# Row sums of a fused attention kernel on the matmul engine, two working PSUM banks in place of three, and a new order of work

## Chip, cores and metric

One Trainium2 chip, all 8 cores. Each core handles one batch element with the same program and shares nothing with the others. The metric is the device time in microseconds of the slowest core. A program on this chip varies from core to core, mainly with the clock that its matmul engine (TensorE, PE in the profile) is granted.

## What is computed

Two transformer layers on x (224 tokens of 512 channels, fp32) with a context of 750 tokens. The first is a PixArt-like block, the second a DiT-like one; both have 16 heads of 32. Cut to what matters here:

```python
def block(x, cond, context):
    x = x + gate * attn(rope(q(adaln(x))), rope(k(adaln(x))), v(adaln(x))) @ wo     # self: p = 0, 3
    x = x + attn(q(norm(x)), k(context), v(context)) @ wo_c                         # cross: p = 1, 4
    x = x + gate * gelu(adaln(x) @ w1 + b1) @ w2                                     # FFN: p = 2, 5
    return x

def attn(q, k, v):
    w = softmax(q @ k.T * scale)
    return w @ v
```

Rope belongs to the first layer only, the gates to the second, and the context is normalised in the second layer.

## The kernel before

**Work and stages.** Six phases `p` = 0 to 5 follow each other: self attention, cross attention, FFN, twice. The projections keep fp32 accuracy with three passes over operands split in a high and a low fp32r part (`three_passes`): `hi = round(x)` on ScalarE (ACT), `lo = x - hi` on VectorE (DVE) or GpSimd (POOL). 160 weight chunks of 128x512 come by DMA through 5 raw buffers (`raw`); `LO_ENGINES` says for each chunk whether POOL or DVE does the subtraction. 16 chunks of the context's weights have their own 3 raw buffers (`craw`).

**Attention.** It goes by groups of 4 heads (`HG`), 4 groups for each phase. For a group: project (`f`), split (`h`), spread the heads over stacked rows (`k`), compute the row maxima of the scores (`m`: a matmul into one of two `ps_max` banks and a reduction on DVE), put the maximum in two bf16 parts into rows 96 and 97 of the stacked query (`t`: four transposing matmuls of `mhl` into a working bank, then a copy on ACT), so that the score matmul (`s`, two `ps_s` banks) gives the score less its maximum; ACT takes the exponent into `pt`, which holds two tiles. In a self phase a group has one tile of 2 x 112 keys, in a cross phase three tiles of 2 x 125 keys. `a` multiplies a tile of `pt` with the values, four heads side by side in four column strips of 32 of PE, into `ps_o`.

**Row sums before.** The first two tiles of a cross group are added up on POOL into `es` (event `e`, lines 1221 to 1226: three additions of 125x896). Event `z` (line 798) then multiplies `es` and the last tile with ones, in the same four strips, into `ps_sum`, which shares a bank with `ps_o`. A self group has no `e`; its `z` takes the tile straight. `o` on DVE waits for `z` and the last `a`, takes the reciprocal (line 994) and multiplies; `d` splits the result; `y` projects it. The exponent of a tile two later waits for `a` and for `e` or `z`.

**PSUM.** Eight banks: 3 working (`wk`), 2 `ps_max`, 2 `ps_s`, 1 for `ps_o` and `ps_sum`. The working banks go round in program order over `x`, `ctx`, `f`, `fc`, `k`, `t`, `v`, `vc`, `gate` and `y` (`v` and `y` take two), and PE waits until the last holder of a bank has been read out (`bank_free`).

**Order.** Every engine runs through one list of events written out by hand, `ORDER`, a letter each (`LETTERS`), and does its part of each event in that order. So a wait holds up all that is behind it on that engine: on PE, ACT, DVE and POOL, and on SP, which issues all DMAs (the weight loads at `w` and `cw`, with `RAW` and `CRAW` chunks of lead). Work on the context for a phase (`X` transposes, `K` keys, `V` values) is strewn into earlier phases.

Of the kernel before, what the change touches and what calls it, by code (L numbers as in the profile page):

```python
# [20 lines left out]
ALU = mybir.AluOpType  # L21
# [25 lines left out]
CRAW, CSLOTS = 3, 5  # L47
KSLOTS = 3
WORK_BANKS, MAX_BANKS = 3, 2
# [44 lines left out]
def ctx_stream():  # L94
    return [c for layer in range(2) for c in
            [("fc", layer, 0)] + [("vc", layer, k) for k in range(KT)] + [("fc", layer, g) for g in range(1, NG)]]
# [17 lines left out]
               vc="V", ln="l", nrm="n", x="x", rb="b", f="f", h="h", k="k", v="v", m="m", t="t", s="s", a="a", e="e", z="z", o="o",  # L114
# [4 lines left out]
lXXXnCCwlnXXXCwwwwTwCXXCVVwwWwxxwKKffCwHKhhVfHZKwwwwwVkkkhfHkHZfwwhfwmmVkkhwVCmmtwwkwwfmKwssCCmvwwwtKHKsLkhfHskkmhkatwWm  # L119
mkZzmthowwssKwwtdsswCmmkkkakHsszmmtstsodmmssHZaztssoazdyowwwwwwdyrrllnnwxxwwwwfwWLhffkmkmmmmCCmmmhftkLmmsskmmmmmmSmmmmtm  # L120
mhssmmessssemmaammsstmmwssLkmmhwwwamkmmmmsCmmmtszmmossmmsssseammsswsskmmktmmatmmmessmsmdsmazoessmmsseamtmsmsssdmmamasstz
sssssseeoaABssassadzoywwwwdyrlwrlnwwnxxXXXbuwwuwXuwDXXwuwDwwwuuDDDwwwwwwuuwwDwuuwwKwwwDuHXXwwwDuDwwwKCDDwwwwDuwwuuwwuDDH
DwwwDrKKlrnlWnxxwwwwfhfhfwkkhkwwwfwmkhkmfwfkkkmtmhhfmmfssttwwmvwwwwmZsskkkkghsstmmwwwawwsVmmhzoskkkkttmmasmmzdsssttoWssb
azLdwwHssodVwwazodHZyyrlrlVVnnbxxwLVfhfwwkwwhVmmkkmCCmmmmmKHmmtKHmssmZfmmkfmmwwwKhhHmmtKmssmmmessmmssemmasLsmmssmmHZkkmm
tammstmsmmmssmmammzeossssemmLassmmtsskmmdaammktmmssmmmssmmzosestmssemasmmssmasmmsdastzosssessasseasssgadzoydyrrllnnxxuww
wwwuuuwwDDDwwwuuwwwDwuwuDDwwuuDwwuDwwwwDwuwDuwwDDwuwuuDbDDDrr
# [3 lines left out]
LO_ENGINES = """  # L130
PPVPPPPVPPVPPVPVPVPVPVPPPPVPVPPVPPVVVVVPVVVVPVPVPPVVPPPVPPPPVVPVVVPVVVVPPPPPPVVPVVPPVPVVVVVVVPPVVVPPPPVVVVPVVVVV
"""


CTX_LO_ENGINES = "PPVPVPPPPPPPPPPP"


def events_by_kind():
# [18 lines left out]
        e=[e for e in ctx_tiles if e[0] in cross and e[2] < CT // 2 - 1], z=groups, o=groups, d=groups,  # L157
        y=[(p, part) for p in attention for part in range(2)], r=tiles, u=slices, dn=slices)
    return {kind: [(kind,) + e for e in es] for kind, es in rest.items()}

# [6 lines left out]


def lo_on_pool(chunk):
    return "".join(LO_ENGINES.split())[SPLIT.index(chunk)] == "P"  # L170


def ctx_lo_on_pool(i):
    return CTX_LO_ENGINES[i] == "P"


class Signals:
# [5 lines left out]
    def __init__(self, nc, ctx):  # L183
# [47 lines left out]
        self.fc_lo = new("fc_lo")  # L231
# [14 lines left out]
        self.e_added = new("e_added")  # L246
        self.sum_full = new("sum_full")
# [4 lines left out]
        self.a_lo = new("a_lo")  # L252
# [25 lines left out]
def counts(e):  # L278

    kind = e[0]  # L280
    if kind == "w":
        c = MAIN[e[1]]
        if c[0] in ("mod", "gate"):
            return dict(mod_done=1)
        return {"w_hi": 1, "w_lo_pool" if lo_on_pool(c) else "w_lo_dve": 1}
    if kind == "cw":
        return {"c_hi": 1, "c_lo_pool" if ctx_lo_on_pool(e[1]) else "c_lo_dve": 1}
    if kind in ("f", "h", "fc", "hc", "rb", "y", "r", "o", "m", "x"):
        p = e[1]
        layer = p if kind in ("fc", "hc") else p // 3  # L290
# [15 lines left out]
    if kind == "x":  # L306
        return {"x_full": 1, "x_mod": 2, "x_hi": 2, ("x_lo_pool", "x_lo_dve")[e[2]]: 2}
    if kind == "o":
# [49 lines left out]
def program(nc, io):  # L358
    with ExitStack() as ctx:
# [59 lines left out]
        mx, mx2, mhl = sb("mx", [TP, HG, TT]), sb("mx2", [TP, HG, TT, 2]), sb("mhl", [TP, HG, TT, 2], BF16)  # L419
        rec, af = xm[:, 2, :], xm[:, 3, :]  # L420
        es = xa_all.rearrange("p t d -> p (t d)")[:, 0:HG * N].rearrange("p (h n) -> p h n", h=HG)
# [10 lines left out]
        ps_o_all = psum("ps_o", [P, 512])  # L432
        ps_o, ps_sum = ps_o_all[:, 0:N], ps_o_all[:, N:2 * N]
# [107 lines left out]
        def _(sp):  # L541
# [29 lines left out]
            for e in events:  # L571
# [34 lines left out]
        def _(pe):  # L606
# [707 lines left out]
```

## Time and profile before

| What | Value |
|---|---|
| Time, median of 3 runs | 512.68 us (511.56 to 513.81) |
| The profiled execution's own time | 513.85 us |
| Span of its slowest core (core 4) | 511.4 us |
| Spans of all cores | 499.4 to 511.4 us |
| Mean granted PE clock | 0.908 (core 4) to 0.936 (core 2) |
| PE busy | 434.3 us, 85% of the span |
| DVE, ACT, POOL busy | 363.5, 269.5, 193.5 us |

The span runs from a core's first instruction to its last. "Busy" of PE is the union of overlapping matmuls; the granted clock is the share of 2.4 GHz, with 0.5 for 1.2 GHz. A chain of waits names, for each moment, the work that the end hung on.

### The profile page before, as it was taken

The page shows a single profiled execution, that of the slowest core. Times are in us where ns is not written, and L with a number is a line of the kernel's source. Part 1 is how long each engine was busy: PE and PEld are TensorE (multiplying, and loading weights), DVE is VectorE, ACT ScalarE, POOL GpSimd, SP SyncE. Part 2 cuts the span into 40 slices and gives each one's busy share as a digit, 9 for nine tenths or more (in the row PEclk, how much of TensorE's full clock was granted, in tenths as well). Part 3 has the DMA queues.
Part 4 walks back from the last instruction along what each step waited for, and adds up shares of the span by engine and source line. Part 5 has one row for each costly group of instructions (what it writes and reads, how often), then busy time and mean ns, then how long its engine had stood idle before and what let it go on. Part 6 is the DMA issues. An engine that isn't in the chain of part 4 may idle for free.

```text
span 511.4 us, 8754 instructions; the slowest of 8 cores (499.4 to 511.4 us)
## 1 busy us (share of the span) xinstructions
PE 434.3 (85%) x3056; PEld 342.1 (67%) x3056; DVE 363.5 (71%) x748; ACT 269.5 (53%) x548; POOL 193.5 (38%) x175
## 2 busy tenths in 40 slices
PE   1189899888588889867999989999989999859996
PEld 1169788755465565536898778757878665549884
DVE  0669899885988677688776758685667787465555
ACT  8224453772226565525666478672546655517762
POOL 2405542342311675644216641025443554522430
PEclk9989899986676799986999989989989898978999
DMA  7774655743493160022777625595265440004651
GB/s 187 219 199 135 178 146 190 205 128 100 125 232 74 50 165 3 2 81 81 208 211 238 166 89 142 183 191 127 63 166 139 135 93 1 3 1 109 222 182 36
DMA packets 33410, 66.51 MB, mean 130 GB/s; under 512 B 3690, under 2 KB 3690, under 8 KB 33368
## 3 DMA queue, kind: packets, MB, share of 16 engines
q1 hardware_dynamic: 33368, 65.97, 46.7%
q8 instruction: 25, 0.41, 0.4%
q14 instruction: 17, 0.14, 0.1%
HBM read 59.35 MB, written 6.60 MB: 129 GB/s over the span
## 4 chain that ended last, share of the span: by engine, by line
PE 60%; DVE 20%; issue 5%; ACT 5%; POOL 4%; DMA 3%; SPq 1%; DVEq 0%; ACTq 0%; POOLq 0%
PE wk L64 6%; PE ps_s L761 6%; PE wk L65 6%; PE wk L66 6%; PE ps_o L780 5%; PE ps_max L731 5%; PE ps_o L798 3%; DVE sb_raw L845 3%; PE wk L663 3%; ACT sb_pt L1134 3%; DMA sb_res<-x 2%; PE ps_max L64 2%; PE ps_max L65 2%; PE ps_max L66 2%; DVE sb_w_lo_parts L850 2%
## 5 line engine op out<-in xcount | busy, mean ns | idle before, releaser
L1191 POOL TENSOR_TENSOR sb_w_lo_parts<-sb_raw,sb_w_hi_parts 128x512 fp32r<-128x512 f32 x54 | 74.1, 1382 | 96.4 <-ACT sb_w_hi_parts L1048 96.4
L1134 ACT ACTIVATE sb_pt<-ps_s 125x448 f32<-125x448 f32 (+1 forms) x128 | 63.9, 541 | 49.8 <-PE ps_s L761 44.7
L972 DVE TENSOR_REDUCE sb_mx<-ps_max 112x1 f32<-112x376 f32 x128 | 65.5, 545 | 26.0 <-PE ps_max L731 23.1
L1048 ACT ACTIVATE sb_w_hi_parts<-sb_raw 128x512 fp32r<-128x512 f32 x112 | 65.8, 623 | 26.9 <-DMA sb_raw<-main 13.5
L761 PE MATMUL ps_s<-sb_qst,sb_kstc 98*125 98x224 f32 (+1 forms) x256 | 50.9, 313 | 6.6 <-ACT sb_pt L1134 4.3
L850 DVE TENSOR_TENSOR sb_w_lo_parts<-sb_raw,sb_w_hi_parts 128x512 fp32r<-128x512 f32 x58 | 48.2, 858 | 11.5 <-ACT sb_w_hi_parts L1048 10.3
L761 PEld LDWEIGHTS ps_s<-sb_qst,sb_kstc 98*125 98x125 f32 (+1 forms) x256 | 39.3, 203 | 21.4 <-ACT sb_pt L1134 9.3
L731 PE MATMUL ps_max<-sb_kstc,sb_qst 96*112 96x376 f32 x128 | 46.1, 403 | 8.3 <-DVE sb_mx L972 5.8
L845 DVE CUSTOM_DVE_ANT_0 sb_raw<-sb_raw,sb_cond_row 128x512 f32<-128x512 f32 x48 | 37.8, 816 | 3.6 <-DMA sb_raw<-main 3.5
L994 DVE RECIPROCAL sb_xm<-ps_o 128x224 f32<-128x224 f32 x16 | 24.9, 1556 | 18.5 <-PE ps_o L798 18.5
L731 PEld LDWEIGHTS ps_max<-sb_kstc,sb_qst 96*112 96x112 f32 x128 | 22.6, 190 | 22.9 <-issue 17.4
L1230 POOL TENSOR_TENSOR sb_xl<-sb_xm,sb_xh 128x224 fp32r<-128x224 f32 x16 | 11.9, 745 | 60.3 <-ACT sb_xh L1143 60.3
L1221 POOL TENSOR_TENSOR sb_xa<-sb_pt 125x896 f32<-125x896 f32 x8 | 17.0, 2121 | 45.0 <-ACT sb_pt L1134 28.2
L64 PE MATMUL wk<-sb_xh,sb_w_hi_parts 128*128 128x224 f32 x96 | 29.5, 307 | 4.5 <-POOL sb_xl L1205 4.0
L663 PE MATMUL wk<-sb_src,sb_selector 128*96 128x224 f32 x192 | 27.2, 278 | 6.3 <-DVE sb_gate L959 3.1
L1006 DVE TENSOR_TENSOR sb_qst<-sb_xm,sb_qst 128x224 fp32r<-128x224 f32 x32 | 14.5, 459 | 20.7 <-ACT sb_qst L1156 20.2
L65 PE MATMUL wk<-sb_xl,sb_w_hi_parts 128*128 128x224 f32 x96 | 29.1, 303 | 0.0
L66 PE MATMUL wk<-sb_xh,sb_w_lo_parts 128*128 128x224 f32 x96 | 28.9, 301 | 0.0
L663 PEld LDWEIGHTS wk<-sb_src,sb_selector 128*96 128x96 f32 x192 | 23.2, 169 | 8.6 <-issue 7.0
L640 PE MATMUL wk<-sb_ident,sb_ctx_raw 125*128 125x125 f32 x48 | 10.1, 372 | 21.3 <-DVE sb_cl L924 13.0
L64 PE MATMUL ps_s<-sb_xh,sb_w_hi_parts 128*128 128x224 f32 x88 | 26.0, 296 | 1.8 <-POOL sb_xl L1205 1.8
L1210 POOL TENSOR_TENSOR sb_srck<-sb_fca,sb_srck 128x374 fp32r<-128x374 f32 (+1 forms) x16 | 16.1, 1005 | 27.7 <-ACT sb_srck L1099 27.7
(147 smaller groups left out, 1184.2 us busy)
## 6 DMA issues: line engine op xcount, KB each, us to landing
sb_raw<-main SPq DMA_DIRECT2D x160, 256.0 KB, 3.5
sb_kstc<-kflat SPq DMA_DIRECT2D x24, 375.0 KB, 7.4
kflat<-sb_srck SPq DMA_DIRECT2D x8, 750.0 KB, 5.0
sb_craw<-ctxw SPq DMA_DIRECT2D x16, 256.0 KB, 5.0
sb_ctx_raw<-ctx SPq DMA_DIRECT2D x2, 672.0 KB
sb_row_bias<-rows SPq DMA_DIRECT2D x4, 224.0 KB, 4.5
sb_res<-x SPq DMA_DIRECT2D x1, 448.0 KB, 12.1
out<-sb_res SPq DMA_DIRECT2D x2, 224.0 KB, 2.3
```

The source lines that it names most:

```text
L64: pe.matmul(out, a_hi, b_hi, start=first, stop=False)
L65: pe.matmul(out, a_hi, b_lo, start=False, stop=False)
L66: return pe.matmul(out, a_lo, b_hi, start=False, stop=last)
L663: mm = pe.matmul(to[0:STACK, jj * N:(jj + 1) * N], selector[:, c0:c0 + STACK], src[:, unit(e), part, :], start=(part == 0), stop=(part == 1))
L731: mm = pe.matmul(ps_max[0:TP, b, 0:HALF], qst[0:STACK, g % 2, j, q * TP:(q + 1) * TP], kstc[0:STACK, g % 3, j, c0:c0 + HALF], start=True, ...
L761: mm = pe.matmul(ps_s[0:kp, b, k * N:(k + 1) * N], keys[0:STACKM, g % (3 if cross else 2), j, kt * kp:(kt + 1) * kp], qst[0:STACKM, g % 2, ...
L845: dve.tensor_tensor_reduce(raw[:, i % RAW, :], raw[:, i % RAW, :], cond_row[:], 1.0, 0.0, ALU.mult, ALU.add, accum_out=to).then_inc(s.mod_ ...
L850: dve.tensor_tensor(lo, raw[:, i % RAW, :], f32(hi), ALU.subtract).then_inc(s.w_lo_dve, 1)
L972: dve.tensor_reduce(mx2[:, u // 4, u // 2 % 2, u % 2:u % 2 + 1], ps_max[0:TP, b, 0:HALF], AX.X, ALU.max).then_inc(s.max_free, 1)
L1048: act.activation(split_chunk(c)[0], raw[:, i % RAW, :], ACT.Copy).then_inc(s.w_hi, 1)
L1134: act.activation(probs(p, g, c)[:, j, :, :], ps_s[0:kp, nth[e] % 2, 0:2 * N].rearrange("p (a n) -> p a n", a=2), ACT.Exp, scale=SCALE).the ...
L1191: pool.tensor_tensor(lo, raw[:, i % RAW, :], f32(hi), ALU.subtract).then_inc(s.w_lo_pool, 1)
```

## The change

- `z` and `e` are gone. In `a`, each half tile's four value matmuls are followed by four matmuls of the same probabilities with ones, accumulated over all tiles of the group. `o` waits for `a` alone, and the exponents no longer wait for POOL.
- `ps_sum` gets a bank of its own; `WORK_BANKS` goes from 3 to 2.
- `mhl` has 98 columns, 96 of them zero (set once on DVE), and the transposes of `t` write rows 0 to 97 of the working bank; ACT still copies rows 96 and 97.
- `CRAW` goes from 3 to 2.
- The engine of the low part is now chosen for each `w`, `cw`, `hc`, `x` and `d`: chunks on POOL 64 of 112 (54 before), `cw` 8 of 16 (14), `hc` 11 of 16 (16), `x` 7 of 12 (6), `d` 14 of 16 (16); the others on DVE.
- `ORDER` is new (869 letters, 901 before, of which 32 were `e` and `z`), and the stream of context weights has the keys of group 1 ahead of the values.

```diff
-CRAW, CSLOTS = 3, 5
+CRAW, CSLOTS = 2, 5
-WORK_BANKS, MAX_BANKS = 3, 2
+WORK_BANKS, MAX_BANKS = 2, 2
...
-            [("fc", layer, 0)] + [("vc", layer, k) for k in range(KT)] + [("fc", layer, g) for g in range(1, NG)]]
+            [("fc", layer, 0), ("fc", layer, 1)] + [("vc", layer, k) for k in range(KT)] + [("fc", layer, 2), ("fc", layer, 3)]]
...
 ORDER = """
-lXXXnCCwlnXXXCwwwwTwCXXCVVwwWwxxwKKffCwHKhhVfHZKwwwwwVkkkhfHkHZfwwhfwmmVkkhwVCmmtwwkwwfmKwssCCmvwwwtKHKsLkhfHskkmhkatwWm
+XXXXXXCCllXnnwwwXwCCTwwwwWxxCwwKfKCHKHKZLwwwwwhCVVfhfHHZVwwfKKVkkkhwwkfwwkkhmmfVhmmHwHkwfVCwwCtkhmmsstKmwwssmkkkthwwZCCW
...
-mx, mx2, mhl = sb("mx", [TP, HG, TT]), sb("mx2", [TP, HG, TT, 2]), sb("mhl", [TP, HG, TT, 2], BF16)
+mx, mx2, mhl = sb("mx", [TP, HG, TT]), sb("mx2", [TP, HG, TT, 2]), sb("mhl", [TP, HG, TT, STACKM], BF16)
...
-        ps_o_all = psum("ps_o", [P, 512])
-        ps_o, ps_sum = ps_o_all[:, 0:N], ps_o_all[:, N:2 * N]
+        ps_o_all = psum("ps_o", [P, 2, 512])
+        ps_o, ps_sum = ps_o_all[:, 0, 0:N], ps_o_all[:, 1, 0:N]
...
-                            mm = pe.matmul(to[STACK:STACKM, c0:c0 + TP], mhl[:, j, q, :], ident_bf[0:TP, 0:TP], start=True, stop=True)
+                            mm = pe.matmul(to[0:STACKM, c0:c0 + TP], mhl[:, j, q, :], ident_bf[0:TP, 0:TP], start=True, stop=True)
...
                     for k in range(2):
+                        kt = 2 * c + k
                         for j in range(HG):
-                            kt, h = 2 * c + k, g * HG + j
-                            mm = pe.matmul(ps_o[HD * j:HD * (j + 1), 0:N], vals[0:kp, kt, HD * h:HD * (h + 1)], probs(p, g, c)[:, j, k, :],
-                                           start=(kt == 0), stop=(kt == tiles - 1))
+                            h = g * HG + j
+                            pe.matmul(ps_o[HD * j:HD * (j + 1), 0:N], vals[0:kp, kt, HD * h:HD * (h + 1)], probs(p, g, c)[:, j, k, :],
+                                      start=(kt == 0), stop=(kt == tiles - 1))
+                        for j in range(HG):
+                            mm = pe.matmul(ps_sum[HD * j:HD * (j + 1), 0:N], ones[0:kp, 0:HD], probs(p, g, c)[:, j, k, :], start=(kt == 0), stop=(kt == tiles - 1))
                     mm.then_inc(s.av_done, 1)
...
-                        last_tiles = p0 % 3 == 0 or c0 == CT // 2 - 1
-                        act.wait_ge(*((s.sum_full, at("sum_full", ("z", p0, g0))) if last_tiles else (s.e_added, at("e_added", ("e", p0, g0, c0)))))
```

Around the end of phase 1, where the second layer's context is normalised (`A`, `B`), the list reads `stzsssssseeoaABssassadzoyw` before and `stasssodssABasssssaayodyw` after.

## Rows read from the trace of the kernel before

**Rows 1.** The page's part 1: busy time and its share.
```profile
PE 434.3 (85%) x3056; PEld 342.1 (67%) x3056; DVE 363.5 (71%) x748; ACT 269.5 (53%) x548; POOL 193.5 (38%) x175
```

**Rows 2.** Cores: span and mean granted clock.
```profile
core 2: 499.4 us, clock 0.936
core 4: 511.4 us, clock 0.908
```

**Rows 3.** Busy time in the prologue, phases 0, 1 and 4; fourth from last the clock.
```profile
0.00:36.40 36.40, 13.29 (x47) 10.66 (x48) 15.65 (x36) 16.92 (x24) 8.55 (x20) 0.95 0.73 195
36.40:129.40 93.00, 84.42 (x586) 69.06 (x584) 79.01 (x169) 46.15 (x96) 36.82 (x32) 0.91 0.55 159
129.40:230.10 100.70, 80.48 (x592) 55.36 (x592) 78.48 (x173) 46.90 (x93) 46.06 (x36) 0.83 0.34 89
357.00:453.80 96.80, 89.90 (x693) 65.50 (x691) 65.62 (x133) 49.46 (x102) 43.45 (x32) 0.95 0.32 83
```

**Rows 4.** The chain of waits in phase 4: start, us, what.
```profile
398.69 2.11 POOL sb_xa L1224
409.32 0.89 PE ps_o L780 x16
410.74 1.27 PE ps_o L798 x24
416.17 0.29 PE wk L747 x4
417.92 1.65 PE ps_o L780 x32
433.44 0.55 ACT sb_pt L1134
445.93 1.34 PE ps_o L798 x24
```

**Rows 5.** The chain of waits at the end of phase 1.
```profile
214.55 2.10 POOL sb_xa L1226
216.65 0.17 POOL sb_crs L1179
216.89 1.35 POOL sb_crs L1181
219.07 3.34 DVE sb_ctx_raw L893 x5
```

**Rows 6.** DVE in order of time, same place: the last statistics.
```profile
215.16 0.18 DVE L831 BATCH_NORM_AGGREGATE sb_cmv<-sb_cst 125x2 f32<-125x6 f32 x1
```

**Rows 7.** PE in order of time: a transpose event, and a full-width transpose.
```profile
36.67 0.93 PE L629 MATMUL wk<-sb_ident,sb_xa 112*128 112x112 f32 x8
415.67 0.50 PE L731 MATMUL ps_max<-sb_kstc,sb_qst 96*112 96x376 f32 x2
416.10 0.36 PE L747 MATMUL wk<-sb_ident_bf,sb_mhl 112*2 112x112 bf16 x4
```

**Rows 8.** The chain of waits in phase 3: four narrow score matmuls.
```profile
335.53 0.59 PE ps_max L735 x4
```

**Rows 9.** Who waited for whom: us in total, times, longest.
```profile
PE ps_max L731 <- DVE sb_mx L972: 5.8, 15, 1.0
PE wk L663 <- DVE sb_gate L959: 3.1, 2, 2.4
PE wk L663 <- DVE sb_fs L938: 1.7, 1, 1.7
```

**Rows 10.** DVE in order of time, prologue.
```profile
16.47 0.69 DVE L829 BATCH_NORM_STATS2 sb_st<-sb_res 112x6 f32<-112x512 f32 x1 [15.57 <-DMA sb_res<-x]
37.34 1.77 DVE L912 TENSOR_SCALAR sb_xm<-wk,sb_mod 128x224 f32<-128x224 f32 x4 [2.81 <-PE wk L629]
```

**Rows 11.** Busy time in stretches of 10 us; columns as in rows 3.
```profile
110.00:120.00 10.00, 8.59 (x71) 5.67 (x74) 5.27 (x9) 5.66 (x12) 2.61 (x4) 0.51 0.26 100
160.00:170.00 10.00, 9.34 (x52) 6.09 (x56) 6.87 (x13) 5.14 (x9) 4.52 (x3) 0.50 0.00 1
```

More of the change, by code:

```diff
@@ L156, in events_by_kind, with lo_signal @@
         s=[e + (j,) for e in ctx_tiles for j in range(HG)], a=ctx_tiles,
-        e=[e for e in ctx_tiles if e[0] in cross and e[2] < CT // 2 - 1], z=groups, o=groups, d=groups,
+        o=groups, d=groups,
         y=[(p, part) for p in attention for part in range(2)], r=tiles, u=slices, dn=slices)
     return {kind: [(kind,) + e for e in es] for kind, es in rest.items()}
+LO_EVENTS = {kind: [e for e in es if kind != "w" or MAIN[e[1]][0] not in ("mod", "gate")] for kind, es in events_by_kind().items() if kind in LO_ENGINES}
+LO_ON_POOL = {e: letter == "P" for kind, es in LO_EVENTS.items() for e, letter in zip(es, LO_ENGINES[kind], strict=True)}
+LO_SIGNALS = dict(w="w_lo", cw="c_lo", x="x_lo", d="a_lo", hc="fc_lo")
+def lo_signal(e):
+    return LO_SIGNALS[e[0]] + ("_pool" if LO_ON_POOL[e] else "_dve")
 def make_schedule():
@@ L230, in __init__ @@
         self.fc_hi = new("fc_hi")
-        self.fc_lo = new("fc_lo")
+        self.fc_lo_pool = new("fc_lo_pool")
+        self.fc_lo_dve = new("fc_lo_dve")
         self.rows_done = new("rows_done")
@@ L251, in __init__ @@
         self.a_hi = new("a_hi")
-        self.a_lo = new("a_lo")
+        self.a_lo_pool = new("a_lo_pool")
+        self.a_lo_dve = new("a_lo_dve")
         self.u_full = new("u_full")
@@ L582, in _ @@
                     _, layer, g = e
-                    sp.wait_ge(s.fc_lo, at("fc_lo", ("hc", layer, g, 1)))
+                    for i in range(2):
+                        sp.wait_ge(*lo_ready(("hc", layer, g, i)))
                     sp.dma_start(f32(kflat[layer, g].rearrange("a p n -> p a n")), f32(srck[:])).then_inc(s.kw_out, 16)
@@ L850, in _ @@
                         dve.tensor_tensor(lo, raw[:, i % RAW, :], f32(hi), ALU.subtract).then_inc(s.w_lo_dve, 1)
-                elif kind == "cw" and not ctx_lo_on_pool(e[1]):
+                elif kind == "cw" and not LO_ON_POOL[e]:
                     i = e[1]
@@ L913, in _ @@
                                           ALU.mult, ALU.add).then_inc(s.x_mod, 1)
-                    if half:
+                    if not LO_ON_POOL[e]:
                         for kk in range(2):
@@ L1187, in _ @@
                     c = MAIN[i]
-                    if c in plan.split_at and lo_on_pool(c):
+                    if c in plan.split_at and LO_ON_POOL[e]:
                         hi, lo = split_chunk(c)
@@ L1191, in _ @@
                         pool.tensor_tensor(lo, raw[:, i % RAW, :], f32(hi), ALU.subtract).then_inc(s.w_lo_pool, 1)
-                elif kind == "cw" and ctx_lo_on_pool(e[1]):
+                elif kind == "cw" and LO_ON_POOL[e]:
                     i = e[1]
@@ L1201, in _ @@
                     rstd(cmv, crs, eps[0:CP, 1, 0:CT], neghalf[0:CP, 0:CT], s.crstd, s.cvar, at("cvar", e), at("crstd", e))
-                elif kind == "x" and e[2] == 0:
-                    for k in range(2):
-                        pool.wait_ge(s.x_hi, at("x_hi", e, k))
+                elif kind == "x" and LO_ON_POOL[e]:
+                    for kk in range(2):
+                        k = 2 * e[2] + kk
+                        pool.wait_ge(s.x_hi, at("x_hi", e, kk))
                         pool.tensor_tensor(xl[:, k, :], xm[:, k, :], f32(xh[:, k, :]), ALU.subtract).then_inc(s.x_lo_pool, 1)
-                elif kind == "hc":
+                elif kind == "hc" and LO_ON_POOL[e]:
                     c0, c1 = KCOLS[e[3]]
```

139 lines of the change are left out of this document (59 added, 80 removed).

## Prediction

> **What bounds the kernel now.** I read the page's busy shares first: PE is busy for 85% of the span, DVE 71%, POOL 38% [rows 1]. Then the cores: from 499.4 to 511.4 us at clocks from 0.936 to 0.908 [rows 2], so 2.4% of span goes with 3% of clock for one program: PE's pace sets the end. Then busy time by stage [rows 3]. PE is busy 84.4 of 93.0 us in phase 0, 80.5 of 100.7 in phase 1 and 89.9 of 96.8 in phase 4. In phase 4 only 6.9 us are left for PE to win, whatever becomes free elsewhere; phase 1 has 20.2 idle us and the lowest clock, 0.83; the prologue has 23.1 idle us. Last, the chain of waits and who waited for whom, for the places where POOL or a bank decides.
>
> So the question is what the change does to PE's work, and which idle time of PE it removes.
>
> **Row sums in `a`.** In a cross group PE has now three `a` of 16 matmul instructions at 0.89 us and one `z` of 24 at 1.27 [rows 4]: 3 x 0.89 + 1.27 = 3.94 us. After the change it has three `a` of 32. The chain has two adjacent `a`, 32 instructions of the same shape, in 1.65 [rows 4], so 4.95, which is 1.01 more. Eight cross groups: +8.1 us. A self group's `a` and `z`, 2 x 0.89, become 1.65: -0.13, for eight groups -1.0. The price stands at PE's full clock; four of the groups lie in phase 1 at 0.83 [rows 3], which makes their 4.0 us 4.9, so +0.8 with rounding.
>
> Not all of it lies on the path. In the last two groups of a cross phase no maxima are left to fill PE, and it waits for ACT: an exponent takes 0.55, four make a tile, 2.2 us [rows 4]. PE's part of such a tile is eight score matmuls, some 1.2 us (two narrow ones take about 0.3 by [rows 8], x4 0.59), and `a` 0.89: 2.1, just under ACT. After the change it is 1.2 + 1.65 = 2.9, and PE sets the pace. Six tiles took 6 x 2.2 + 2 x 1.3 = 15.8 and will take 17.4, +1.6 where the sum above counted +2.0 and the change of pacer frees exponent waits (about 0.5 a tile with each switch between engines, for perhaps two tiles). I take off 1.5 for each cross phase, 3.0; bounds 0 and 4.0 (all of the 2.0 of both). Row sums together: 8.1 - 1.0 + 0.8 - 3.0 = **+4.9**, bounds +4 and +8.
>
> **Padded transposes.** Four take 0.29 us in the chain [rows 4], and the first starts at 416.10, where two maxima ahead of it began at 415.67 [rows 7] with a pace of about 0.17: some 0.09 us are lost on the way in. So 0.38 an event now. After it, weights are 98 columns wide instead of 2. The nearest row is the full-width transpose of 112 rows, eight in 0.93 [rows 7], which less the last one's latency is 0.10 each: 0.40 an event. 32 events x 0.02 = **+0.6**. From below: the pace of 0.29 stays and the way in is free, -2.9. From above: the narrow score matmuls at 0.59 for four [rows 8], +6.7. I take the transposes' row, as it has their shape.
> The Trainium skill (TensorEngine Tiling (Array Packing), Key Properties) says that a change of tiling mode drains the engine; the 0.09 us above is what this trace shows of it, and by that rule alone the 32 events give 2.9 us back, the sum is 508.2, and it is a rival below. The Trainium skill (TensorE: Matmul & The Clock Gate, LDWEIGHTS) has a weight load cost its columns over 1.2 GHz, by which estimate 98 columns take 82 ns, and the event 0.33, no more than now with its drain; so a little gain rather than my little loss.
>
> **Adds off POOL.** They are 6.4 us of POOL for a group, but PE sees them in few places. At the end of phase 1 the last addition ends at 216.65 and only then POOL takes the context's reciprocal root (0.17 and 1.35), for which DVE's normalisation and the last `o` wait [rows 5]. But DVE's last statistics end at 215.34 [rows 6], so without the additions POOL starts 1.3 us sooner, not 6.4: what is late next is DVE's own row of statistics. In phase 4 an exponent waits for an addition of 2.11 [rows 4]; other work covers some, I take 1.0. At the end of a cross phase `z` with its 1.34 [rows 4] leaves the way to `o`, for 0.76 more of `a`: 0.6. Together **-3.0**, bounds 0 and -8 (each of the eight groups ends about 1 us sooner).
>
> **Two working banks.** By the lists, the holder of a bank and its next user stand with nothing else of PE between them 53 times of 164 before (three banks) and 67 times after (two). PE now loses 3.1 and 1.7 us to banks that DVE's rope reads out [rows 9]. An extra tight pair costs at most the copy that must end, 0.55 like an exponent [rows 4]: 14 x 0.55 = 7.7. From below nothing, as a pair after 12 matmuls of a projection outlasts the copy. I take **+2.0**. `v` and `y` hold both banks, and context values behind `y` must wait for its read-out; in the six stage ends PE is idle there anyway. `CRAW` 2 makes SP wait one chunk sooner at a `cw`, with the main chunks queued behind it; five raw buffers cover a landing. Nothing, and 1 or 2 us if they run dry.
>
> **Prologue.** DVE now waits 15.57 us for x ahead of its first context piece and 2.81 at 37.34 for PE's transposes of x, which stand behind two `V` [rows 10]. The new list has six `X` ahead of `l` and no `V` ahead of `x`. That frees DVE's 2.8 us and moves up some 1.5 us of low parts; the values are due later on PE, 24 matmuls of 0.2 = 5 us, in phase 0, whose PE has 8.6 idle [rows 3]. I take **-2.5**, bounds -5 and +2.
>
> **Rest of the order, and low parts.** Ten more chunks on POOL, with 51 us of additions gone, free DVE, for which PE waits 5.8 us at the maxima [rows 9] and 4.8 at the rope; I take a third of these 10.6, rounded down: **-3.0**. Bounds -8 and +5, as a new order can also lose what the old one had.
>
> **Sum.** 4.9 + 0.6 - 3.0 + 2.0 - 2.5 - 3.0 = -1.0. The profiled execution took 513.85 with a span of 511.4, and is 1.2 above the median; its own time becomes 512.8, and the median **511.7**, no change that can be told (0.5% is 2.6 us: faster below 510.1, slower above 515.2).
>
> **Rivals.**
> - *The clock comes back* (faster). From 110 to 180 us PE runs for long at half clock although it is 86 to 93% busy [rows 11], and all of phase 1 at 0.83, where phase 4 with the same work has 0.95 [rows 3]. More PE work in `a` and fewer waits could keep it up: 80.5 x (1 - 0.83/0.95) = 10 us less, with the sum 502. Against it: PE was busy in those stretches already, and one more idle place can take a clock as well.
> - *Banks* (slower). One mechanism: PE stalls for a working bank in the projections of phases 0, 1 and 3, whose DVE is full (79.0 of 93.0 us in phase 0 [rows 3]). All 14 tight pairs cost their 0.55, 7.7 in place of 2.0: 517.4, and more where DVE is late with a rope. It decides from some 5.5 us of new bank waits. For it: two of the three long waits of PE in [rows 9] are of this kind. Against: the lists put few users close.
> - *The adds were hidden* (no gain). POOL has 193 of 511 us of work; if only PE's extra work counts and the order gives nothing back, -3.0 becomes 0 and the order's -3.0 half: 516.
> - *The way in is free* (faster). If the padded events lose the 0.09 us of [rows 7] and keep their 0.29, the transposes are worth -2.9 in place of +0.6: 508.2. Against it: weights 49 times as wide must be loaded somewhere.
> - *Nothing hidden in `a`*: the +4.9 becomes +8: 515. I count it with the hidden adds.
>
> **How the numbers follow.** The forecast, all terms near what I took, has 0.35; its own range is 507 to 516, about half of the way to the terms' bounds, and it gives faster 0.08, same 0.19, slower 0.08. The free way in has 0.05, all faster. The clock has 0.25, all faster. The banks have 0.22, all slower. Hidden adds have 0.13: same 0.06, slower 0.07. So faster 0.38, same 0.25, slower 0.37. The range of eight in ten reaches from the clock's 502 to past the banks' case, 521, as that one has no upper end; what is left out is about half of the clock's case, 0.12, and a sixth of the banks', 0.04.
>
> **What would show it.** PE's instructions for `ps_o` and `ps_sum` rise from 832 (192 + 192 + 128 and 256 + 64) to 1,024, all in `a`, each `a` of 32 in about 1.65 us; POOL busy falls by 51 us less the ten chunks' 14, plus what `cw`, `hc` and `d` move to DVE (some 14): near 142. Four padded transposes in the chain: 0.40 right, 0.6 or 0.2 wrong. At the end of phase 1, DVE's normalisation starts right after the statistics and the root. Waits of PE for readers of `wk`: 5 us or so in all; above 10 the banks' case. The clock of phase 1 near 0.83; at 0.95 the clock's case. The prediction is wrong, above all, if PE's busy time does not rise by 5 to 8 us at the same clock.

## The result, and the profile after

The changed kernel takes 505.53 us (median of 4 runs, 504.97 to 508.38) where the kernel before, in turns with it, takes 512.36 (511.56 to 513.81). The ratio is 0.9875, 95% interval 0.9831 to 0.9918: faster by 1.2%, or 6.8 us. A second measurement gave 0.9886 (0.9844 to 0.9929), 505.57 us. The forecast was 511.7: the time is 6.2 us below it, inside the range of eight in ten (502 to 521) though outside the forecast's own range (507 to 516), and on the faster side, to which I had given 0.38.

The profiled execution took 505.64 us, with a span of 503.9 on its slowest core, number 6. First the busy shares of the page:

```profile
PE 434.4 (86%) x3248; PEld 344.8 (68%) x3248; DVE 346.7 (69%) x750; ACT 272.0 (54%) x548; POOL 141.4 (28%) x150
```

Then its shortest and longest core (span, mean granted clock of TensorE):

```profile
core 3: 497.8 us, clock 0.958
...
core 6: 503.9 us, clock 0.941
```

Beside [rows 1, 2]: PE has 192 instructions more, and on the slowest core the same busy time to 0.1 us. The clock is higher on every core (0.941 to 0.958, before 0.908 to 0.936), so a fairer pair is the best core of before and the slowest of after, as their clocks are close (0.936 and 0.941). Windows over the whole span of these two, before first:

```profile
0.00:512.00 512.00, 425.92 (x3056) 336.01 (x3056) 362.03 (x748) 269.27 (x548) 193.55 (x175) 0.94 0.46 130
0.00:512.00 512.00, 434.36 (x3248) 344.84 (x3248) 346.73 (x750) 271.97 (x548) 141.44 (x150) 0.94 0.49 130
```

At nearly the same clock PE is busy 8.4 us longer. POOL has lost its additions. DVE is 17 us less busy. The low parts of the chunks have 11 of these (58 of 0.86 us before, 48 of 0.79 after), of which 4 come back for six more context chunks. Much of the rest is instructions that became shorter at the same count and shape: 24 of the rope's last step take 0.40 us in place of 0.61 in the mean, 6 of the context's normalisation 0.54 in place of 0.76.

Then busy time by stage, as in [rows 3] and [rows 11]: the columns are the window, its length, busy us of PE, PEld, DVE, ACT and POOL with instructions in brackets, PE's granted clock, DMA share and GB/s. The rows are the prologue, phase 0, phase 1, phase 4, and a stretch of ten:

```profile
0.00:32.00 32.00, 9.22 (x35) 6.53 (x36) 16.80 (x42) 16.60 (x24) 8.06 (x19) 1.00 0.80 204
32.00:122.50 90.50, 83.33 (x597) 69.61 (x597) 74.97 (x172) 46.83 (x95) 27.81 (x24) 1.00 0.68 169
122.50:222.00 99.50, 84.12 (x691) 58.24 (x689) 74.16 (x175) 46.59 (x93) 14.61 (x18) 0.85 0.30 81
354.00:443.00 89.00, 83.50 (x745) 61.65 (x744) 59.09 (x131) 48.90 (x100) 16.34 (x19) 0.96 0.29 74
150.00:160.00 10.00, 9.45 (x54) 6.66 (x57) 7.04 (x17) 5.67 (x11) 1.43 (x2) 0.50 0.25 71
```

The last residual addition of a phase marks its end. Mean over the eight cores of the profiled execution, in us:

| End of | phase 0 | phase 1 | phase 2 | phase 3 | phase 4 | phase 5 |
|---|---|---|---|---|---|---|
| before | 126.1 | 225.7 | 286.8 | 353.6 | 446.2 | 501.1 |
| after | 124.3 | 222.6 | 286.3 | 353.4 | 441.6 | 497.1 |

So 1.8 us are won by the end of phase 0 and 1.3 in phase 1, 2.7 are lost in the feed-forward stage behind it, and phase 4 wins 4.4. The slowest cores alone (4 before, 6 after) show 6 us won by the end of phase 0, but single cores end that phase at 123.1 to 129.3 before and at 123.1 to 126.8 after.

From 32 us to its end, phase 0 had a clock of 0.90 to 0.96 on the cores of before and has 0.98 to 1.00 now. In phase 1 it rose from 0.83 to 0.86 before to 0.85 to 0.91. On core 6 it is at half clock from 150 to 160 us, where PE is busy 9.45 of 10 us.

The chain of waits in phase 4, with start, length and count. One `a` is the run of L790 (values) and L793 (sums), and the transposes are L756:

```profile
408.52 0.52 PE ps_o L790 x8
409.04 0.38 PE ps_o L793 x8
409.42 0.38 PE ps_o L790 x8
409.79 0.38 PE ps_o L793 x8
410.17 0.53 PE ps_max L740 x2
410.70 0.20 PE wk L756 x4
...
430.78 0.90 PE ps_o L790 x8
431.68 0.75 PE ps_o L793 x8
432.43 0.75 PE ps_o L790 x8
433.17 0.75 PE ps_o L793 x8
```

An `a` of 32 takes 0.52 + 3 x 0.38 = 1.66 us; the later one, at half clock, takes 0.90 + 3 x 0.75 = 3.15. Four padded transposes take 0.20, where four narrow ones took 0.29 [rows 4]. At the end of the cross phase the chain is PE's own from 429.87 to the output projection; no exponent stands in it.

The chain at the end of phase 1, where [rows 5] had an addition on POOL:

```profile
212.75 0.19 DVE sb_cmv L827
212.95 0.07 issue
213.02 0.21 POOL sb_crs L1180
213.23 0.07 issue
213.29 1.35 POOL sb_crs L1182
214.64 0.03 issue
214.67 0.04 DVE sb_ctx_raw L889
214.71 0.42 issue
215.13 2.37 DVE sb_ctx_raw L889 x5
```

POOL starts its root 0.08 us after DVE's last statistic ends, and the normalisation follows. Last, who PE waited for (total us, times, longest):

```profile
PE wk L638 <- DVE sb_xa L879: 10.0, 6, 3.2
PE wk L649 <- DMA sb_ctx_raw<-ctx: 8.0, 1, 8.0
PE ps_max L740 <- DVE sb_mx L967: 6.5, 19, 0.6
PE wk L64 <- DVE sb_xm L908: 6.2, 4, 5.1
PE wk L649 <- DVE sb_cl L919: 6.0, 5, 2.9
PE wk L638 <- DVE sb_cl L919: 5.0, 2, 2.7
```

Here the banks can be seen: the 5.1 us (L64 behind DVE's modulation of x) and the 5.0 (L638 behind a low part of the context) are PE instructions waiting for a working bank that DVE still reads, nearly all in the prologue (at 31 and 25 us). In the kernel with three banks (below) and in the one before, neither row is there. In the middle of phases, where I had looked for it, little is waited for.

### The profile page after: what moved, and what is told of

Its sections match the earlier page's. It is cut to its first block, busy times and chain, and to the rows that moved or that the text cites. A ratio compares the mean times of both kernels' runs of the same rounds, so it can differ in the third digit from the quotient of the medians.

```text
span 503.9 us, 9092 instructions; the slowest of 8 cores (497.8 to 503.9 us)
## 1 busy us (share of the span) xinstructions
PE 434.4 (86%) x3248; PEld 344.8 (68%) x3248; DVE 346.7 (69%) x750; ACT 272.0 (54%) x548; POOL 141.4 (28%) x150
## 4 chain that ended last, share of the span: by engine, by line
PE 65%; DVE 15%; ACT 9%; issue 5%; POOL 4%; DMA 1%; DVEq 0%; ACTq 0%; POOLq 0%
PE wk L64 8%; PE wk L66 7%; PE wk L65 7%; PE ps_max L740 5%; PE ps_o L790 5%; PE ps_s L770 5%; PE ps_o L793 4%; PE wk L672 3%; PE ps_max L65 3%; PE ps_max L66 3%; PE ps_max L64 3%; DVE sb_mx L967 3%; ACT sb_pt L1135 3%; PE ps_s L64 2%; DVE sb_xm L988 2%
## 5 line engine op out<-in xcount | busy, mean ns | idle before, releaser
L1192 POOL TENSOR_TENSOR sb_w_lo_parts<-sb_raw,sb_w_hi_parts 128x512 fp32r<-128x512 f32 x64 | 85.9, 1357 | 144.8 <-ACT sb_w_hi_parts L1051 144.8
L770 PE MATMUL ps_s<-sb_qst,sb_kstc 98*125 98x224 f32 (+1 forms) x256 | 49.3, 300 | 7.0 <-ACT sb_pt L1135 4.2
L770 PEld LDWEIGHTS ps_s<-sb_qst,sb_kstc 98*125 98x125 f32 (+1 forms) x256 | 37.5, 192 | 19.8 <-issue 7.7
L846 DVE TENSOR_TENSOR sb_w_lo_parts<-sb_raw,sb_w_hi_parts 128x512 fp32r<-128x512 f32 x48 | 37.1, 793 | 13.6 <-ACT sb_w_hi_parts L1051 12.5
L1009 DVE TENSOR_TENSOR sb_qst<-sb_xm,sb_qst 128x224 fp32r<-128x224 f32 x32 | 16.7, 527 | 33.1 <-ACT sb_qst L1157 32.9
L793 PE MATMUL ps_o<-sb_pt,sb_ones 125*32 125x224 f32 (+1 forms) x512 | 38.5, 373 | 0.0
L1216 POOL TENSOR_TENSOR sb_xl<-sb_xm,sb_xh 128x224 fp32r<-128x224 f32 x14 | 9.5, 681 | 100.3 <-ACT sb_xh L1144 100.3
L672 PE MATMUL wk<-sb_src,sb_selector 128*96 128x224 f32 x192 | 28.9, 278 | 3.0 <-ACT sb_kstc L1111 1.1
L64 PE MATMUL wk<-sb_xh,sb_w_hi_parts 128*128 128x224 f32 x96 | 28.2, 294 | 2.3 <-POOL sb_xl L1207 2.1
L64 PE MATMUL wk<-sb_ch,sb_cw_hi_parts 128*128 128x374 f32 (+1 forms) x64 | 23.9, 374 | 5.5 <-DVE sb_xm L908 5.5
L64 PE MATMUL ps_s<-sb_xh,sb_w_hi_parts 128*128 128x224 f32 x88 | 25.9, 294 | 1.8 <-POOL sb_xl L1207 1.8
L1126 ACT ACTIVATE sb_qst<-wk 2x448 fp32r<-2x448 f32 x32 | 17.0, 536 | 18.2 <-PE wk L756 17.6
```

Source lines behind the costliest of these rows:

```text
L64: pe.matmul(out, a_hi, b_hi, start=first, stop=False)
L672: mm = pe.matmul(to[0:STACK, jj * N:(jj + 1) * N], selector[:, c0:c0 + STACK], src[:, unit(e), part, :], start=(part == 0), stop=(part == 1))
L770: mm = pe.matmul(ps_s[0:kp, b, k * N:(k + 1) * N], keys[0:STACKM, g % (3 if cross else 2), j, kt * kp:(kt + 1) * kp], qst[0:STACKM, g % 2, ...
L793: mm = pe.matmul(ps_sum[HD * j:HD * (j + 1), 0:N], ones[0:kp, 0:HD], probs(p, g, c)[:, j, k, :], start=(kt == 0), stop=(kt == tiles - 1))
L1192: pool.tensor_tensor(lo, raw[:, i % RAW, :], f32(hi), ALU.subtract).then_inc(s.w_lo_pool, 1)
```

## The experiments

Ratios are to the kernel before, measured in turns on the same chip, with 95% intervals. Their PE waits and clocks are of the profiled execution.

**The change again, and the transposes left narrow.** The first is the changed kernel unedited. The second writes only the two rows that are needed:

> The changed kernel itself, as the yardstick for the three beside it. Expected ratio to the kernel before 0.985 to 0.990 (505 to 507 us), mean clock 0.94 to 0.96.

```diff
-mm = pe.matmul(to[0:STACKM, c0:c0 + TP], mhl[:, j, q, :], ident_bf[0:TP, 0:TP], start=True, stop=True)
+mm = pe.matmul(to[STACK:STACKM, c0:c0 + TP], mhl[:, j, q, STACK:STACKM], ident_bf[0:TP, 0:TP], start=True, stop=True)
```

> The changed kernel with the transposes of t writing rows 96 and 97 only, from two columns of weights, as before the change; all else as changed. If the padding is what holds the clock up (theory A), the clock falls back to about 0.92 and the time to 510 to 512 us. If the gain comes from the new order (theory B), 504 to 506 us with the clock of the changed kernel: by the rows of before, padding costs 0.02 us an event, or gives 0.09 back.

Again: 505.57 us, 0.9886 (0.9844 to 0.9929). Narrow: 509.17 us, 0.9961 (0.9934 to 0.9989). The chain of the narrow kernel in phase 3, and then the weight loads of the two kernels, narrow first (ns min/median/max; first and last start; partitions times columns):

```profile
319.73 0.29 PE wk L756 x4
320.01 0.59 PE ps_s L770 x4
```

```profile
L756 PEld LDWEIGHTS wk<-sb_ident_bf,sb_mhl x128: 79/83/126, 79.2 to 429.2; 112*2 112x2 bf16 x128
```

```profile
L756 PEld LDWEIGHTS wk<-sb_ident_bf,sb_mhl x128: 120/123/203, 78.9 to 425.8; 112*98 112x98 bf16 x128
```

The load of 98 columns is 40 ns longer and PE hides it; the four transposes take 0.20 in place of 0.29. The way in shrinks too: PE stands idle for nothing that the profile shows 2.9 to 3.7 us in 10 to 14 places ahead of the narrow transposes, and 1.4 us in 4 ahead of the padded ones (cores 0, 2, 4 and 6 of each). So the padding is worth 3.6 us here, 0.11 for each of 32 events, and the mean clock hardly moves (0.951 and 0.947 over all cores of all runs compared).

**All parts in the old order.** Row sums, two banks, padding and two raw context buffers, with the old list (less its `e` and `z`), the old context stream and the old engines for the low parts:

```diff
-XXXXXXCCllXnnwwwXwCCTwwwwWxxCwwKfKCHKHKZLwwwwwhCVVfhfHHZVwwfKKVkkkhwwkfwwkkhmmfVhmmHwHkwfVCwwCtkhmmsstKmwwssmkkkthwwZCCW
+lXXXnCCwlnXXXCwwwwTwCXXCVVwwWwxxwKKffCwHKhhVfHZKwwwwwVkkkhfHkHZfwwhfwmmVkkhwVCmmtwwkwwfmKwssCCmvwwwtKHKsLkhfHskkmhkatwWm
...
-    hc="VVPVPPVPPPPVPPPP",
-    x="VPPVPVVPPVPP",
+    hc="PPPPPPPPPPPPPPPP",
+    x="PVPVPVPVPVPV",
```

> Row sums in a, two working banks, padding and two context buffers as changed, but the old order of events (its e and z taken out), the old stream of context weights and the old choice of engines for the low parts. Theory A (padding, denser matmul work): 505 to 508 us, the clock as in the changed kernel. Theory B (order): 512 to 518 us, as the two banks and the extra matmuls then cost and nothing gives back.

548.94 us, 1.0721 (1.0676 to 1.0767). The parts without the order cost 37 us, where my terms for them made +4.5. Who PE waited for (core 5):

```profile
PE wk L649 <- DVE sb_cl L919: 15.5, 5, 9.2
PE wk L638 <- DVE sb_xa L879: 14.2, 7, 3.9
...
PE wk L64 <- DVE sb_cl L919: 4.4, 1, 4.4
```

The mean clock is 0.904 to 0.928, so neither the row sums nor the padding bring that of the changed kernel, though from 32 to 122 us it is 0.95 to 1.00 (see the part on the clock below).

**The adds back in the new order.** `e` behind the last score of each cross group's first two tiles, `z` behind the last `a`; otherwise the changed kernel:

```diff
-vsfsmkhtwwaowwwmmLsskkdamtkssmkmotwmmdtssKtassssoadywwwwwodyrrllnnwwxxwwwwfhffkkmmmmwwhfmLmkkhmmmmtmmmmmmCCmmHtssmmssmms
+vsfsmkhtwwazowwwmmLsskkdazmtkssmkmotwmmdtssKtazssssoazdywwwwwodyrrllnnwwxxwwwwfhffkkmmmmwwhfmLmkkhmmmmtmmmmmmCCmmHtssmms
...
-                        for j in range(HG):
-                            mm = pe.matmul(ps_sum[HD * j:HD * (j + 1), 0:N], ones[0:kp, 0:HD], probs(p, g, c)[:, j, k, :], start=(kt == 0), stop=(kt == tiles - 1))
...
+                    parts = [pt[:, :, k, :] for k in range(2)] + [es[0:kp]] * cross
...
+                        pool.tensor_tensor(to, to, pt[:, :, 0, :], ALU.add).then_inc(s.e_added, 1)
```

> The changed kernel's order, banks, padding and engines, with the adds of the first two tiles back on GpSimd (three for each cross group, each right behind its tile's last exponent in the list) and one row-sum event per group right after its last a. If taking row sums to the matmul engine is worth something (theory C): 508 to 512 us, with exponents and the end of phase 1 waiting for GpSimd. If it is a cost that the order pays for (my prediction's +4.9): 501 to 504 us.

535.51 us, 1.0462 (1.0419 to 1.0505). Phase 0 ends where it did (124.0 in the mean of the cores, 124.3 in the changed kernel), phase 1 12.5 us later. A wait of the slowest core, and then two cores of this one execution:

```profile
PE ps_o L811 <- POOL sb_xa L1249: 5.1, 1, 5.1
```

```profile
core 0: 533.2 us, clock 0.867
...
core 2: 514.9 us, clock 0.919
```

In an order in which nothing is laid out for the additions, PE stands 5.1 us for one of them. Phase 1 takes 12.8 us longer in the mean of the cores: PE is idle 8 us more of it, and busy 4.6 us longer with fewer instructions, at a clock of 0.75 where the changed kernel has 0.87. So both waits and clock have a part. DVE's six instructions of the context's normalisation, which runs beside additions here, take 1.12 us each in place of 0.54. Half of the cores have 0.867 to 0.873 and 531 to 533 us over the whole kernel, the others 0.916 to 0.919 and 514 to 518. The 30 us are the price of additions in an order made without them, not that of the old row sums in their own order.

**The parts one by one in the kernel before.** Two working banks only:

```diff
-WORK_BANKS, MAX_BANKS = 3, 2
+WORK_BANKS, MAX_BANKS = 2, 2
```

> The kernel before with two working banks in place of three and nothing else. Theory A (the second bank is what the old order could not pay): 530 to 540 us, most of the 37 us by which the full change in the old order was slower. Theory B (my +2.0, at most +7.7): 514 to 520 us, so that the row sums cost the rest.

536.21 us, 1.0440 (1.0387 to 1.0493): +22.6. Windows of the two kernels over the feed-forward stage behind phase 1, before first, then two banks:

```profile
229.14:290.23 61.09, 55.71 (x351) 49.02 (x352) 46.01 (x84) 36.51 (x78) 26.05 (x23) 0.91 0.63 186
```

```profile
236.92:302.43 65.51, 59.68 (x351) 52.77 (x352) 42.62 (x84) 36.97 (x78) 25.79 (x23) 0.84 0.58 174
```

And waits of PE of the same core (two banks) up to the end of phase 0:

```profile
PE wk L64 <- DVE sb_cl L924: 4.4, 1, 4.4
...
PE wk L663 <- ACT sb_kstc L1108: 1.6, 1, 1.6
```

The two waits are bank waits, and stand in no row of before's core 4 there; the one behind the same L924 that before has too grew from 13.0 to 15.2 us. Together 8.2 us more, against 3.1 behind `sb_gate` that before's core has [rows 9] and this one has not. Between these two cores phase 0 ends 6 us later, and 8.9 later in the mean of all eight. Phase 3 takes 4.4 us longer (7.3 in the mean), with 4.2 of new waits of this kind (2.0, 1.1 and 1.1 behind ACT's copies). The feed-forward stage loses 4.4 us (2.7 in the mean) with no bank wait in it over 0.7 us: PE runs the same 351 instructions in 4.0 us more, at 0.84 instead of 0.91. So from phase 1 on a lost bank costs twice in this order, by waits and by clock. In phase 0 it costs by waits alone, as the clock there is higher than with three banks (below).

Row sums only, with three banks and narrow transposes. To keep the third bank this kernel leaves the accumulation over key tiles out (every matmul starts its own group) and multiplies the ones by the cosine table instead of the probabilities; instructions and shapes are those of the change:

```diff
-                                           start=(kt == 0), stop=(kt == tiles - 1))
+                                      start=True, stop=True)
+                        for j in range(HG):
+                            mm = pe.matmul(ps_sum[HD * j:HD * (j + 1), 0:N], ones[0:kp, 0:HD], cos[0:kp, 0:N], start=True, stop=True)
```

> The kernel before with only the row sums moved to the matmul engine: three working banks, old order, old engines, narrow transposes; ps_sum stays in the bank of ps_o. It leaves the accumulation over key tiles out (each matmul of ps_o and ps_sum starts afresh) and the ones multiply the cosine table in place of the probabilities; instructions, shapes and waits are those of the change. Theory A: 508 to 517 us (my +4.9 for the matmuls less 3.0 for the adds). Theory B: 525 to 540 us, if the extra matmuls fall in places where nothing hides them.

527.64 us, 1.0314 (1.0245 to 1.0384): +16. In the mean of the cores phase 1 is 6.6 us longer and phase 4 8.4. PE is busy 8.4 us longer in phase 1, at a clock of 0.79 instead of 0.84, and 5.7 in phase 4, at 0.95 instead of 0.97.

Padding with two raw context buffers (the padded tile needs the third one's room), and the two buffers alone:

```diff
-CRAW, CSLOTS = 3, 5
+CRAW, CSLOTS = 2, 5
...
-mm = pe.matmul(to[STACK:STACKM, c0:c0 + TP], mhl[:, j, q, :], ident_bf[0:TP, 0:TP], start=True, stop=True)
+mm = pe.matmul(to[0:STACKM, c0:c0 + TP], mhl[:, j, q, :], ident_bf[0:TP, 0:TP], start=True, stop=True)
```

> The kernel before with padded transposes, and with two context buffers, for which the padding needs the room; nothing else. The changed kernel lost 3.6 us when its padding was undone. If that holds by itself: 507 to 509 us. If the padding only fits the new order, or if the third context buffer was worth something: 511 to 514 us.

> The kernel before with two context buffers in place of three and nothing else, beside the one that also had the padding (ratio 1.000). If the padding is worth 3 us in the old order too and the buffer costs it again: 514 to 517 us. If both are nothing there: 511 to 513 us.

513.40 us, 0.9998 (0.9959 to 1.0036), and 512.15 us, 1.0018 (0.9997 to 1.0039). Two buffers cost nothing that can be told. The padding's 3.6 us don't show in the old order; the intervals leave 3 us open there, so it may be partly hidden rather than absent.

**Three banks in the changed kernel.** First as above, with the accumulation left out and the cosine table in place of the probabilities:

```diff
-WORK_BANKS, MAX_BANKS = 2, 2
+WORK_BANKS, MAX_BANKS = 3, 2
...
-        ps_o_all = psum("ps_o", [P, 2, 512])
+        ps_o_all = psum("ps_o", [P, 512])
```

> The changed kernel with three working banks, ps_sum in the bank of ps_o again. It leaves out the accumulation over key tiles and multiplies the cosine table with ones in place of the probabilities, as in the other kernel of this kind. Theory A (the new order has been laid out around two banks): 503 to 507 us, 0 to 2 us under the changed kernel's 505.5. Theory B (two banks cost the changed kernel too): 495 to 502 us.

499.37 us, 0.9733 (0.9689 to 0.9778). Then with the whole computation: values and sums share a bank, four matmuls of zeros over 448 columns open it at the start of a group, and none of the others starts a group:

```diff
+                    if c == 0:
+                        for j in range(HG):
+                            pe.matmul(ps_o_all[HD * j:HD * (j + 1), 0:2 * N], zeros[0:kp, 2 * N:2 * N + HD], zeros[0:kp, 0:2 * N], start=True, stop=False)
...
-                                      start=(kt == 0), stop=(kt == tiles - 1))
+                                      start=False, stop=False)
...
-                            mm = pe.matmul(ps_sum[HD * j:HD * (j + 1), 0:N], ones[0:kp, 0:HD], probs(p, g, c)[:, j, k, :], start=(kt == 0), stop=(kt == tiles - 1))
+                            mm = pe.matmul(ps_sum[HD * j:HD * (j + 1), 0:N], ones[0:kp, 0:HD], probs(p, g, c)[:, j, k, :], start=False, stop=(kt == tiles - 1))
```

> The changed kernel with three working banks and the whole computation: ps_sum shares the bank of ps_o, opened for each group by four bf16 matmuls of zeros over both (448 columns, four strips side by side, about 0.2 us a group, some 3 us for all 16). The kernel of this kind without its accumulation took 499.4 us, 0.973 of the kernel before. If the third bank is what gave that: 500 to 503 us, faster than both kernels. If it was the left-out accumulation or the other operand: 505 us or more.

499.10 us (496.88 to 502.46), 0.9783 (0.9746 to 0.9820). It agrees with the kernel that left things out, within the two intervals, so what was left out there did not make the gain. It beats both kernels: 6.4 us under the changed one by medians, 5.3 by the ratios, and the intervals of the two ratios don't meet. Its busy row, and then two of its cores:

```profile
PE 434.0 (87%) x3312; PEld 345.5 (69%) x3312; DVE 347.4 (70%) x751; ACT 269.6 (54%) x548; POOL 141.2 (28%) x150
```

```profile
core 0: 492.9 us, clock 0.943
...
core 4: 499.5 us, clock 0.937
```

64 matmuls more, no more busy time, and at core 4 4.4 us less span than core 6 of the changed kernel at nearly its clock (0.937 and 0.941). The waits L64 behind L908 (6.2 us) and L638 behind L919 (5.0) are gone; waits of L64 behind two low parts (5.2 us behind one of the weights, 2.1 behind one of the context) stand in their place.

**The order alone, in parts.** The changed kernel with the old engines for the low parts (the `LO_ENGINES` edit shown above):

> The changed kernel with the old choice of engine for the low parts (54 chunks, 14 context chunks and all keys and attention outputs on GpSimd) and the new order. If the order of events alone makes the gain: 505 to 507 us. If the choice of engines goes with it, as the order was laid out around it: 508 to 515 us.

519.64 us, 1.0186 (1.0156 to 1.0215): the engines are worth 14 us in the new order. Eight of these are in phase 0, which ends at 130.4 to 134.3 (132.1 in the mean, 124.3 in the changed kernel), with a clock of 0.96 to 0.98 from 32 us to its end. The window 32 to 130 us of core 0:

```profile
32.00:130.00 98.00, 84.29 (x593) 69.84 (x593) 77.72 (x164) 45.66 (x93) 35.87 (x29) 0.99 0.64 167
```

PE is busy for as long as in the changed kernel (83.33) and is idle for 6.5 us more, 4.2 of them for a low part on POOL, which is 8 us busier. In phase 1 the mean clock is 0.84 with the old engines, as in the kernel before, and 0.87 with the new ones.

The kernel before with the new list and context stream up to the end of phase 0, and the old rest (three banks, additions, old engines):

```diff
-lXXXnCCwlnXXXCwwwwTwCXXCVVwwWwxxwKKffCwHKhhVfHZKwwwwwVkkkhfHkHZfwwhfwmmVkkhwVCmmtwwkwwfmKwssCCmvwwwtKHKsLkhfHskkmhkatwWm
...
+XXXXXXCCllXnnwwwXwCCTwwwwWxxCwwKfKCHKHKZLwwwwwhCVVfhfHHZVwwfKKVkkkhwwkfwwkkhmmfVhmmHwHkwfVCwwCtkhmmsstKmwwssmkkkthwwZCCW
```

> The kernel before (three banks, adds on GpSimd, narrow transposes) with the new order up to the end of phase 0 and the old order, less the events already done, from there on. In the changed kernel phase 0 ended about 3 us earlier and with a clock of 0.98 to 1.00 instead of 0.90 to 0.94. If the layout of this stretch is what does it, independently of the row sums: 505 to 509 us, the clock of the first 128 us above 0.97. If it needs the extra matmuls or the padding: 511 to 514 us and a clock there of 0.90 to 0.94.

517.40 us, 1.0132 (1.0108 to 1.0155). Phase 0 ends at 131.9 to 133.2, in the mean 6.6 us later than before, and its clock from 32 us on is 0.89 to 0.94. The new list on its own is worse than the old one; PE waits 5.4 us once for a low part of the weights on POOL. Its phase 0 ends where that of the run with the old engines does (132.7 and 132.1), though the two differ in banks, row sums and padding: the new list needs the new engines.

**The clock in phase 0.** The traces of these runs show what the high clock of phase 0 goes with. Windows from 32 to 122 us on the slowest core of four kernels: before and the same with two banks, then the changed kernel with three banks (whole computation) and as it is.

```profile
32.00:122.00 90.00, 82.22 (x576) 67.93 (x575) 73.89 (x163) 45.84 (x95) 35.93 (x31) 0.90 0.58 168
32.00:122.00 90.00, 78.68 (x509) 66.03 (x509) 70.92 (x162) 41.31 (x86) 32.62 (x27) 0.96 0.55 164
```

```profile
32.00:122.00 90.00, 81.95 (x592) 69.08 (x593) 74.92 (x168) 44.23 (x91) 24.93 (x21) 0.93 0.61 164
32.00:122.00 90.00, 82.83 (x594) 69.23 (x594) 74.91 (x171) 46.83 (x95) 27.81 (x24) 1.00 0.68 169
```

In the mean of eight cores the first pair has 0.92 and 0.98, the second 0.95 and 0.99. Every kernel here with three working banks lies at 0.91 to 0.95 in this window, with either list, and every one with two at 0.98 to 0.99, with either list (up to the end of phase 0: 0.91 to 0.95 and 0.96 to 0.99). So the number of working banks moves this clock, in both orders, and the new list is not needed for it. Why it does is not shown: in the second pair PE is busy for the same time (82.7 and 82.6 us in the mean). Nor is the clock worth its price: phase 0 ends later with two banks in both pairs (135.0 after 126.1 us, 124.3 after 122.9).

**The clock, over all cores.** The mean over the cores of all compared executions: before (328 spans) 504.9 us at 0.924; changed (72) 500.5 at 0.951; narrow (64) 502.5 at 0.947. Within one kernel longer spans go with lower clocks, but by no common price: a line fitted through the cores falls by 2.7 us per 0.01 of clock for before, 3.5 for changed, 1.4 for the changed kernel with three banks and 4.4 for before with two. On the first two lines, at a clock of 0.94, before stands at 500.6 and changed at 504.4. So at an equal clock the changed kernel is some 4 us slower by this relation, and its 0.027 of clock gives about 8 back. This is a relation between cores, not a run in which the clock alone was changed.

## Why the prediction was off

What failed is the method of the sum: each part's cost was taken as what it adds to an order that stays good. The net of the terms, -1.0, missed -6.8 by 6, but single terms missed by up to 40 and cancelled. That the time fell inside the range is luck.

- **Two working banks, +2.0, bound 7.7: mis-sized, most of all.** In the old order they cost 22.6. I counted 14 more tight pairs at one copy of 0.55 each. What the trace shows are single waits of 2 to 5 us, because the holder of a bank waits itself for DVE, and a second cost by the clock that the count had no place for. In the new order the same bank still costs 5 to 6 us. The banks rival's mechanism is thus real, but it did not decide, as the order's gain stands against it.
- **Row sums in `a`, +4.9 less 3.0 for the adds: right for an event, wrong for the sum.** 1,024 instructions for `ps_o`, all in `a`, 1.66 us for 1.65. At the end of phase 1 it came out as read: the root follows DVE's statistics directly (0.08 us), and the 1.3 us between them [rows 5, 6] are gone, not 6.4. At the end of phase 4 PE sets the pace. But in the old order row sums cost 16 instead of 1.9; half clock nearly doubles every such event (3.15 us for an `a`), and phases 1 and 4 grow by 6.6 and 8.4. How this splits between clock and order was not measured.
- **Padded transposes, +0.6: wrong sign, -3.6.** I gave 5 in 100 to the free way in, and 0.20 was one of the two numbers named as wrong. The event fell further than that rival had it: 0.20 for 0.29, besides a part of the way in. By the rule of the Trainium skill (TensorEngine Tiling (Array Packing), Key Properties) a change of tiling mode drains the engine; the trace agrees so far as the narrow form, and not the wide load, is what costs, and PE stands idle ahead of it more often (10 to 14 places, 4 when padded); the drain itself is not seen. Its other rule that I quoted, a load of columns over 1.2 GHz (TensorE: Matmul & The Clock Gate, LDWEIGHTS), makes 82 ns of 98 columns; the load takes 123 and stays hidden, and the measurement decides. I had taken the price of a full-width fp32 transpose, 0.10 us each, for a bf16 one, which takes 0.05.
- **Order, engines and prologue, -5.5: far too small.** From all parts in the old order (548.9) to the changed kernel (505.6) they give 43 us. 14 of these are the engines alone. Phase 0 shows it nearly without the clock: at 0.97 with the old engines and 0.99 with the new ones in the mean, the old ones end it 8 us later, and PE's busy time in it differs by 2 us only. The idle time of DVE's maxima, of which I had taken a third, hardly changed (5.8 to 6.5 us).
- **POOL's busy time: 142 forecast, 141.4 found.** **Bank waits of PE:** some 11 us in two lines, over the 10 that I named for the banks' case, though the kernel was faster.
- **The clock, 0.25 for 502: came in part, and not for its reason.** Fully in phase 0, in part in phase 1, 0.924 to 0.951 in the mean. The rival hoped for more PE work in `a` and fewer waits. But row sums alone lowered the clock of phase 1 (0.84 to 0.79), that of phase 0 rose with the bank taken away, and that of phase 1 goes with the new engines.
- **PE's busy time, 5 to 8 us more at the same clock, the sign that I put above all: held.** It is 8.4 more between the two cores of nearly equal clock, and 10 by lines through all eight cores of both. The slowest cores show none of it, as the higher clock took the same away.
- **The adds were hidden:** not so by time, but what they were worth depends on the order (30 us in the new one), so the rival asked the question wrongly as well.

Open: why the clock of phase 0 is higher with two working banks than with three, and by what the engines of the low parts raise it in phase 1. Open too is whether the parts' costs in the old order add up pairwise: 22.6 + 16 = 38.6 lies near the 37 of all together, with the padding in it.

## What to carry to other kernels

An order written by hand, or searched for, belongs to the buffers and engines that it was made for: a part of a change that moves both can't be priced on the old order, and can be priced only roughly on the new one, so undo each part on both sides and expect terms much larger than their net. A buffer taken away cost here by the waits of its slowest holders, not by one copy for each close pair; where two accumulations live for the same time, one bank opened by zeros for both is worth trying before a working bank is given up. Compare a kernel that is bound by TensorE at equal clock, core by core: busy time that stays the same with more instructions is a gain and a loss at once. And read where a stage ends on all cores: the slowest ones alone show 6 us won by the end of phase 0, where the mean of the eight has 2.

## What the runs showed of the hardware

- Between the cores of one program and one execution, the span goes with the granted clock: 533.2 us at 0.867 beside 514.9 at 0.919. Lines through the cores of four kernels fall by 1.4, 2.7, 3.5 and 4.4 us per 0.01 of clock.
- From 32 to 122 us the granted clock is 0.98 to 0.99 in every kernel with two working PSUM banks and 0.91 to 0.95 in every one with three, in the mean of eight cores; taking one away raises it in the old order, giving it back (with the row sums in the bank of `ps_o`) lowers it in the new one.
- On one core a stretch in which PE was busy 9.45 of 10 us ran at half clock (150 to 160 us), and one with 8.15 of 10 at full (110 to 120).
- DVE instructions take longer where POOL's additions run: six of the context's normalisation take 0.54 us each without the additions, 0.76 in the kernel before and 1.12 with the additions put back into the new order. Which other POOL work does this was not separated.
- Four bf16 transposes with output rows 96 and 97 alone take 0.29 us, with all rows 0 to 97 0.20, though their weights take 123 ns to load in place of 83.
- A matmul of zeros that starts a group over 448 columns can stand for the starts of two accumulations in one bank, in each of four strips of 32 rows. It costs 64 instructions in eight cross and eight self groups, with no rise of PE's busy time (434.0 after 434.4).
